# Three visits of the first filter product for two graphs in place of two visits for each graph

## The diff under test

- The gaussians of two graphs stand side by side (`gau` has 2 x 640 columns), and so do their hidden values. The first product of the two graphs is made in three visits, of 512, 384 and 384 columns: the first in slot 4 of the even step, the others in slots 4 and 8 of the odd step.
- The filters of a graph begin one pair of tiles later (slot 0 of step b+3, before slot 8 of step b+2), and the sum after them too.
- The relu of the first layernorm moves from ScalarE to GpSimd, as max(x - mean, 0); the factor 1/deviation is applied later, by row, as ScalarE copies `rf` out of PSUM in two instructions in place of one.
- The limits are tested two steps earlier at the end. The steps of each engine are written out as even and odd steps in the same order.

```diff
-        gau = sb("gau", [P, HALF])
-        ex = sb("ex", [P, T])
-        hid = [sb(f"hid{k}", [P, T]) for k in range(2)]
+        gau = sb("gau", [P, 2, HALF])
+        ex = sb("ex", [P, 2, 4 * P])
+        hid = sb("hid", [P, 2, T])
...
         def filter_tile(b, t):
 
-            return (b + -2, t - 8) if t >= 8 else (b + -3, t + TILES - 8)
+            return b + -3, t
 
         def scatter_tile(b, t):
 
-            return (b + -3, t - 2) if t >= 2 else (b + -4, t + TILES - 2)
+            return (b + -3, t - 4) if t >= 4 else (b + -4, t + TILES - 4)
...
-        FLAGS_STEP = NB + 3
+        FLAGS_STEP = NB + 1
...
-        ROUNDS = [slice(0, 3 * P), slice(3 * P, HALF)]
-        ROUND_SLOT = [4, 6]
+        VISITS = [(0, 4), (4, 7), (7, 10)]
+
+        def e_column(u):
+
+            return u % 2 * (TILES // 2) + u // 2
...
-            def first_product(e, c):
-
-                if c == 0:
-                    pe.wait_ge(S["gau_d"], e.n + 1)
-                    rows, pairs = e.n + 2, e.pair + 2 + e.p2
-
-                    pe.wait_ge(S["erow_d"], min(rows, NB))
-                    pe.wait_ge(S["oo_d"], min(pairs, NB // 2))
-                wait(pe, S["ex_d"], 2 * e.n + c)
+            def first_product(b, c, k):
+
+                start, stop = VISITS[k]
+                pe.wait_ge(S["gau_d"], 2 * c + (2 if k else 1))
+                if k < 2:
+
+                    pe.wait_ge(S["erow_d"], min(b.n, NB))
+                    pe.wait_ge(S["oo_d"], min(b.pair + 1 + b.p2, NB // 2))
+                wait(pe, S["ex_d"], 3 * c + k)
+                flat = gau[:, :, :].rearrange("p g n -> p (g n)")
                 for s in range(2):
-                    part = ROUNDS[c]
-                    last = mm(psX[:, s, 0:part.stop - part.start], W1T[s * NG:(s + 1) * NG, :],
-                              gau[s * NG:(s + 1) * NG, part])
+                    last = mm(psX[:, s, 0:(stop - start) * P], W1T[s * NG:(s + 1) * NG, :],
+                              flat[s * NG:(s + 1) * NG, start * P:stop * P])
                     last.then_inc(S["x_d"], 1)
...
+            def features_out(q):
+                c = q.pair
+                act.wait_ge(S["rfp"], c + 1)
+                act.wait_ge(S["rs1_d"], c + 1)
...
+                for k in range(2):
+                    last = a(rf[q.pp][:, k, :], psA[:, k, :], ACT.Copy, scale=rs1[:, k:k + 1])
+                last.then_inc(S["rf_d"], 1)
...
+            def centred(f):
+
+                c = f.pair
+                pool.wait_ge(S["mv1_d"], 2 * c + 2)
+                wait(pool, S["h1_d"], 2 * c)
+                g.tensor_scalar(tt1[:, 1], mv1[:, :, 0], -1.0, None, ALU.mult).then_inc(S["ng1_d"], 1)
+                g.tensor_scalar(tt1[:, 0], mv1[:, :, 1], EPS, None, ALU.add).then_inc(S["ve1_d"], 1)
+                pool.wait_ge(S["ng1_d"], c + 1)
+                wait(pool, S["h1Tp"], c)
+                for k in range(2):
+                    g.tensor_scalar(h1[:, k, :], xin[f.pp][:, k, :], tt1[:, 1, k:k + 1], 0.0, ALU.add, ALU.max)\
+                     .then_inc(S["h1_d"], 1)
```

More of the change, by code:

```diff
@@ L245, in build, with bank_free @@
                       ("hn2", lambda b: b + -Z1_STEP, "hn_c2", 1, 1)]]
[L247 to L256, removed]
+        def bank_free(pe, s, use):
+            uses = [(step, *u) for step in range(2) for u in BANK_USES[step]]
+            at = [u[1] for u in uses].index(use)
+            first = next(b for b in (Batch(n) for n in range(-6, NB + 10))
+                         if b.p2 == uses[at][0] and uses[at][2](b).n == s.n)
+            for back in range(1, 20):
+                turn, i = divmod(at - back, len(uses))
+                step, _, pair_of, read, per, add = uses[i]
+                used = pair_of(Batch(first.n - first.p2 + 2 * turn + step))
+                if used.within(NB):
+                    pe.wait_ge(S[read], per * used.pair + add)
@@ L379, in both @@
                 return last
[L381 to L426, removed]
+            def psX_free(b):
+                wait(pe, S["ex_d"], 3 * (b.pair - 1) + b.p2)
+            def edge_rows(b, m):
+                pe.wait_ge(S["w_d"], TILES * m.n + TILES)
+                wait(pe, S["oo_d"], min(prep_pair(b).pair, NB // 2))
+                wait(pe, S["erow_d"], m.n)
+                psX_free(b)
+                nc.tensor.transpose(psE, eT[m.p4][:, :], ident).then_inc(S["et_d"], 1)
@@ new lines, in offsets, with adjacency @@
+            def offsets(b, q):
+                wait(pe, S["oo_d"], q.pair)
+                pe.wait_ge(S["deg_d"], q.pair + 1)
+                if (b + -2).within(NB):
+                    pe.wait_ge(S["erow_d"], b.n - 1)
+                psX_free(b)
+                mm(psO[:, 0:2], upper_s[:, :], deg[:, :])
+                mm(psO[:, 2:4], upper[:, :], deg[:, :]).then_inc(S["offs_d"], 1)
+            def adjacency(q):
+                pe.wait_ge(S[f"a_in{q.pp}"], 16 * q.half + 16)
+                bank_free(pe, q, "adjT")
+                both(lambda k: nc.tensor.transpose(psA[:, k, :], adjin[q.pp][:, k, :], ident)).then_inc(S["adjTp"], 1)
@@ L445, in rest_products @@
[L445 to L449, removed]
+                else:
+                    pe.wait_ge(S["st_d"], 2 * d + 1)
+                bank_free(pe, s, f"hn{n}")
+                both(lambda k: mm(psA[:, k, :], hs[n - 1][:, k, :], adjT[d % RING][:, k, :])).then_inc(S[f"hn_p{n}"], 1)
@@ new lines, in layer, with expands @@
+            def layer(s, n):
+                pe.wait_ge(S[f"hn_c{n}"], s.pair + 1)
+                bank_free(pe, s, f"z{n}")
+                both(lambda k: mm(psA[:, k, :], hnT[:, k, :], lw)).then_inc(S["z_p"], 1)
+            def expands(b, t):
+                e, u = filter_tile(b, t)
+                if b.within(NB):
+                    operands(b, t)
+                if b.within(NB) or e.within(NB):
+                    wait(pe, S["w_d"], min(TILES * b.n + t - 2, TILES * NB))
+                if e.within(NB):
+                    wait(pe, S["msg_d"], TILES * e.n + u - 2)
+                if b.within(NB):
+                    expand(b, t)
+                    expand(b, t + 1)
@@ new lines, in filter_pair, with scatter_pair, even_step @@
+            def filter_pair(b, t):
+                e, u = filter_tile(b, t)
+                if e.within(NB):
+                    filters(b, t, e, u)
+                    filters(b, t + 1, e, u + 1)
+            def scatter_pair(b, t):
+                e, u = scatter_tile(b, t)
+                if e.within(NB):
+                    scatter(e, u)
+                    scatter(e, u + 1)
+            def even_step(b):
+                q, m = prep_pair(b), b + -1
+                s_e, s_2 = b + -E_STEP, b + -Z2_STEP
+                expands(b, 0)
+                filter_pair(b, 0)
+                if s_e.within(NB):
+                    into_features(s_e)
+                scatter_pair(b, 0)
+                expands(b, 2)
+                filter_pair(b, 2)
+                if m.within(NB):
+                    edge_rows(b, m)
+                if s_2.within(NB):
+                    layer(s_2, 2)
+                scatter_pair(b, 2)
+                expands(b, 4)
+                if (b + -2).within(NB):
+                    first_product(b, (b + -2).pair, 0)
+                filter_pair(b, 4)
+                if q.within(NB):
+                    adjacency(q)
+                scatter_pair(b, 4)
+                expands(b, 6)
+                filter_pair(b, 6)
+                if q.within(NB):
+                    ranks(q)
+                scatter_pair(b, 6)
+                expands(b, 8)
+                filter_pair(b, 8)
+                if s_e.within(NB):
+                    neighbours(s_e, 1)
+                scatter_pair(b, 8)
@@ new lines, in odd_step @@
+            def odd_step(b):
+                f, q, m = rf_pair(b), prep_pair(b), b + -1
+                s_d, s_1 = b + -D_STEP, b + -Z1_STEP
+                expands(b, 0)
+                filter_pair(b, 0)
+                if s_1.within(NB):
+                    layer(s_1, 1)
+                scatter_pair(b, 0)
+                expands(b, 2)
+                filter_pair(b, 2)
+                if m.within(NB):
+                    edge_rows(b, m)
+                if q.within(NB):
+                    offsets(b, q)
+                if f.within(NB):
+                    transposed(f)
+                scatter_pair(b, 2)
+                expands(b, 4)
+                if (b + -2).within(NB):
+                    first_product(b, (b + -2).pair, 1)
+                filter_pair(b, 4)
+                if s_d.within(NB):
+                    into_hidden(s_d)
+                scatter_pair(b, 4)
+                expands(b, 6)
+                filter_pair(b, 6)
+                if f.within(NB):
+                    features(f)
+                scatter_pair(b, 6)
+                expands(b, 8)
+                if (b + -2).within(NB):
+                    first_product(b, (b + -2).pair, 2)
```

(156 more changed lines are left out.)

431 lines of the change are left out of this document (176 added, 255 removed).

## The computation

```python
def _L0(r, e, A, W1, b1, W2, b2, Wa, Wd1, bd1, Wd2, bd2):      # e = A = adj
    diff = e[:, :, :, None] - offsets                            # 64 offsets
    g = jnp.exp(coeff * diff * diff)
    h = ssp(jnp.einsum('bijg,fg->bijf', g, W1) + b1)             # the first filter product
    Wf = jnp.einsum('bijf,gf->bijg', h, W2) + b2                 # the second
    rf = jnp.einsum('bjd,fd->bjf', r, Wa)
    y = jnp.einsum('bjf,bijf->bif', rf, Wf * A * A)
    ...                                                          # two dense layers
def _L1(x, adj, W, b):  # twice: h = swish((adj @ h) @ W + b)
    ...
h = relu(layernorm(x)); x = x + _L0(h, adj, adj, ...)
h = relu(layernorm(x)); x = x + _L1(h, adj, ...)
```

## Baseline

| | us |
|---|---|
| device time, median of three (lowest to highest) | 810.05 (809.74 to 811.11) |
| the profiled execution, its own time | 811.0 |
| its span | 808.8 |
| TensorE (PE) busy | 768.6 (95%) |
| TensorE weight loads (PEld) busy | 668.5 (83%) |
| VectorE (DVE) busy | 655.4 (81%) |
| ScalarE (ACT) busy | 671.2 (83%) |
| GpSimd (POOL) busy | 292.9 (36%) |
| chain that ended last, share on PE | 92% |

### Its profile

One profiled execution on the slowest core, in us unless ns is written; L12 is line 12 of the kernel. 1 busy time (PEld: TensorE's weight loads), 2 busy tenths in 40 slices (PEclk: granted clock), 3 DMA queues, 4 the chain that ended last, 5 costly groups with the idle time before them and its releaser, 6 DMA issues.

```text
span 808.8 us, 20766 instructions
## 1 busy us (share of the span) xinstructions
PE 768.6 (95%) x5638; PEld 668.5 (83%) x5638; DVE 655.4 (81%) x2865; ACT 671.2 (83%) x1377; POOL 292.9 (36%) x579
## 2 busy tenths in 40 slices
PE   3799999999999999999999999999999999999972
PEld 2678888888888898888889888888888898888761
DVE  3678888988888889888888888888888888888662
ACT  2577888888898888889888888998888889888853
POOL 3432444324344442433444233344433334432110
PEclk9899999999999999999999999999999999999995
DMA  3111121122121112112211221211021111111100
GB/s 107 47 38 53 54 61 33 53 60 61 38 60 61 41 44 60 61 39 60 60 49 36 61 61 39 60 60 56 29 61 60 54 44 54 48 29 43 54 7 13
DMA packets 46880, 40.66 MB, mean 50 GB/s; under 512 B 4784, under 2 KB 38192, under 8 KB 46768
## 3 DMA queue, kind: packets, MB, share of 16 engines
q1 hardware_dynamic: 46768, 39.35, 16.5%
HBM read 34.81 MB, written 4.52 MB: 49 GB/s over the span
## 4 chain that ended last, share of the span: by engine, by line
PE 92%; DVE 2%; ACT 2%; DMA 1%; issue 1%; POOL 0%; SPq 0%; ACTq 0%; DVEq 0%; POOLq 0%
PE psT L321 44%; PE psY L321 19%; PE psM L321 14%; PE psX L321 12%; PE psM L413 1%; PE psM L402 1%; PE psX L389 1%; DMA cst<-in_packed 1%; DMA eb<-edge_values 0%; DVE Wsc L520 0%; ACT KG L768 0%; DVE msg L528 0%; DVE zs L561 0%; DVE zsig L565 0%; ACT zexp L741 0%
## 5 line engine op out<-in xcount | busy, mean ns | idle before, releaser
L321 PE MATMUL psT<-parts,Q 128*128 128x384 f32 (+1 forms) x1280 | 269.6, 333 | 6.1 <-DVE Wsc L520 4.0
L520 DVE SCALAR_TENSOR_TENSOR Wsc<-KG,cst,psT 128x128 f32<-128x128 f32 x640 | 195.5, 343 | 64.1 <-ACT KG L768 64.0
L321 PEld LDWEIGHTS psT<-wT,hid 128*128 128x128 f32 x1280 | 168.6, 190 | 56.9 <-issue 56.1
L321 PE MATMUL psT<-wT,hid 128*128 128x128 f32 x1280 | 207.9, 285 | 1.0 <-DVE msg L528 0.4
L321 PEld LDWEIGHTS psT<-parts,Q 128*128 128x128 f32 x1280 | 194.0, 193 | 11.3 <-DVE Wsc L520 4.3
L321 PE MATMUL psY<-Wsc,msg 128*128 128x128 f32 x1280 | 196.7, 276 | 0.0
L768 ACT ACTIVATE KG<-psT 128x512 f32<-128x512 f32 x320 | 188.9, 590 | 8.4 <-PE psT L321 7.7
L528 DVE SCALAR_TENSOR_TENSOR msg<-psT,eT,KG 128x128 f32<-128x128 f32 x640 | 193.6, 344 | 1.4 <-PE psT L321 1.3
L321 PEld LDWEIGHTS psY<-Wsc,msg 128*128 128x128 f32 x1280 | 170.9, 192 | 1.6
L864 POOL TENSOR_SCALAR tt<-mv 128x2 f32<-128x2 f32 x64 | 17.6, 275 | 380.9 <-DVE mv L510 378.5
L715 ACT ACTIVATE ex<-psX,cst 128x768 f32<-128x768 f32 (+1 forms) x128 | 100.3, 784 | 9.4 <-PE psX L321 8.9
(11 more groups left out here) (89 smaller groups left out, 1132.4 us busy)
## 6 DMA issues: line engine op xcount, KB each, us to landing
eb<-edge_values SPq DMA_DIRECT2D x128, 160.0 KB, 3.1
xin<-in_x SPq DMA_DIRECT2D x32, 128.0 KB, 3.0
adjin<-in_adj SPq DMA_DIRECT2D x32, 128.0 KB, 3.1
xpost<-in_x SPq DMA_DIRECT2D x32, 128.0 KB, 2.9
out<-res SPq DMA_DIRECT2D x32, 128.0 KB, 2.9
edge_values<-erow SPq DMA_DIRECT2D x64, 5.0 KB
cst<-in_packed SPq DMA_DIRECT2D x1, 582.5 KB, 4.1
iota<-in_slots SPq DMA_DIRECT2D x1, 320.0 KB, 4.8
```

Of the source, the lines that this page charges most:

```text
L321: return nc.tensor.matmul(o, a, b, start=start, stop=stop)
L520: v.scalar_tensor_tensor(Wsc[b.p4][:, t * P:(t + 1) * P], KG[b.p4][:, t, 0, :], tcol[:, t:t + 1], psT[:, bank(b, t), 1, :], ALU.is_equal, ...
```

## Expected

TensorE, busy for all 200 us of the middle, was taken to bound the kernel. From 810.05 us, 12.8 us for the saved visit came off and 2 us for lateness and drain were added: about 799 us, range 794 to 806.

## Timing with the edit

Run time went down by 1.1%.

The changed kernel takes 800.74 us (median of four runs, 800.27 to 801.73), the kernel before 809.91 us beside it. The ratio is 0.9885, with a 95% interval of 0.9873 to 0.9898: about 9.2 us less.

The account below looks back on a forecast made before the run.

Parts of the forecast that it names:

- A visit costs 0.40 us besides its columns.: On TensorE, entering and leaving the half-height products of each visit was said to cost about 0.40 us beyond its columns.
- 32 pairs times 0.40 us, all on the path: On TensorE, one visit of four goes with the columns unchanged, so the kernel was to gain 12.8 us.
- VectorE is busy for 10.65 us of an even step of about 10.9; lateness may cost 0 to 3 us.: In the shortened even step VectorE is nearly full; lateness carried into the odd step was put at 1 us in all.
- The strongest way to the other side.: Odd step, slot 8: a 768-column Exp before the last tiles' copy delays expansions 0.5 us a pair, 16 us, ending about 815.
- The relu's move was put off the path: The relu and ScalarE's shorter work were said to lie off the path; GpSimd, busy 5.58 us of an even step, has room.
- the 1 us forecast: At the end, the drain's one more pair of filter tiles was to cost about 1 us, against a little from earlier limit tests.

## Afterwards

### Why the prediction was right in its number and wrong in its reason

**The measured outcome and its cause.** The kernel went from 809.9 to 800.7 us by two effects of opposite sign. With the rest of the change kept, but four visits a pair of graphs in place of three, the kernel took 794.8 us. So the rest of the change (the later filters, a visit in a later slot, the relu on GpSimd) is worth 15.3 us, from the 810.1 us of the kernel before beside it: it takes away waits of TensorE that its busy time hides. The saved visit, on top of it, costs 5.9 us, as it brings back more waiting than it saves work. The saved visit without the rest was not run, so these are the prices in this order. The lengths of a pair of steps, in us, in the middle of each trace (a late start is what a product's weights come later than they do where nothing waits):

| | before | four visits, the rest changed | three visits, the rest changed |
|---|---|---|---|
| pair of steps | 23.47 | 23.00 | 23.14 |
| its visits | 3.80 | 3.78 | 3.37 |
| its late starts | 0.61 | 0.01 | 0.59 |
| all else | 19.06 | 19.21 | 19.18 |

So between the first and the last kernel the work in the visits shrank by 0.43 us, and the waiting stayed as large as it was, in other places: 0.26 us in the even step and 0.36 in the odd one before, 0.59 and nothing after.

**Forecast: 799 us, 794 to 806; measured: 800.7.** Number and side came out, by two errors that cancel: 12.8 us were forecast for the saved visit, which cost 5.9 us, and the other parts, put at about nothing, brought 15.3. That this adds up near the forecast is luck: the waits that went, 0.60 us a pair, and those that came, 0.58, happen to be alike.

**"A visit costs 0.40 us besides its columns."** This holds as a length of TensorE's work. Measured from one set of weight loads to the next, four visits take 3.80 us a pair of graphs before and three take 3.37 after, 0.43 us less. It comes from going in and out of the products at half height: with the same product at full height, half of its weights zero, the gap in front of the visit went from 0.19 us to nothing. The visit as a whole grew from 1.05 to 1.29 us then, since the two halves no longer ran side by side, and the kernel took 833.2 us. Its columns explain all of those 1.29 us (0.43 for 128), so at full height nothing is paid besides them.

**"32 pairs times 0.40 us, all on the path": this step failed.** It took TensorE to be without waits, because the windows showed it busy for 200 of 200 us. The starts of the weight loads show otherwise. Summed over 23 pairs in the middle, TensorE started products late by 0.61 us a pair before the change, by 0.59 after it, and by 0.01 with four visits and the rest of the change. So with the rest in place three visits have 0.41 us less work a pair and 0.58 more waiting, and nothing of the saving reached the time. The opening note of the Trainium skill's page "Perfetto Trace Analysis" calls matmul busy time "a bad metric, because matmuls are pipelined", and names the busy share of the weight loads in its place. This case's traces agree with the warning, with 0.6 us of waits a pair under a busy time of 100%. Here the waits show in the distances between the starts of the weight loads.

**What made the kernel faster.** Two parts, by the lengths of the steps. In the odd step the second visit moved from slot 6 to slot 8. Before, its Exp stood ahead of ScalarE's copy of rf out of PSUM, and TensorE's neighbour product waited for that copy. With four visits and only this visit put back in slot 6, the kernel took 800.7 us for 794.8 and the odd step 11.91 us for 11.68. So this place alone accounts for 5.9 of the 15.3 us. The later filters are what allows slot 8, by the program's order; a run with the later filters alone was not made. In the even step, before against four visits in the same slots, the length fell from 11.56 to 11.32 us. In the trace of before a VectorE operation of 1280 columns (Q) ran 1.32 us there beside a subtract of GpSimd, and 0.94 in the changed kernel and with four visits. VectorE's copy of the ranks came right behind it, and the neighbour product writes the bank that this copy reads. GpSimd and then VectorE, before:

```profile
413.18 0.74 POOL L857 TENSOR_TENSOR parts<-adjT,parts 128x256 fp32r<-128x256 f32 x1
```

```profile
413.28 1.32 DVE L545 TENSOR_SCALAR Q<-Qdist,oo 128x1280 fp32r<-128x1280 uint16 x1
414.52 0.41 DVE L596 CAST rank<-psM 128x256 f16<-128x256 f32 x1
```

The late starts of this step were 0.26 us a pair before and 0.01 with four visits, which is the 0.24 us. That they went because Q became shorter is read from these rows and was not tested alone.

**Where the saved visit went.** Against the kernel with four visits, the even step lost one of its two visits (0.63 us less of TensorE: 1.90 to 1.27), and the odd step's two grew by 0.22 us (from 384 and 256 columns to twice 384). The odd step paid in full, 11.68 to 11.89 us. The even step got 0.07 of its 0.63 us, 11.32 to 11.25. TensorE reached the later slots earlier, while ScalarE had an Exp of 1024 columns (1.10 us, for 0.88 at 768) in front of one of the copies that VectorE's list entries need, and a Ln (1.14 us for 0.93) in front of the next; the next expansions wait for the entries and the messages behind them. VectorE waited 0.51 us for the first of these copies and was busy without a break from there to the end of the second stall. With half the columns of this Exp and Ln left out and TensorE's visit as it was, the even step fell to 10.78 us and the kernel took 788.5 us. So the link is ScalarE's chain around the wide visit; the run shortened Exp and Ln together, so the share of each stays open.

**"VectorE is busy for 10.65 us of an even step of about 10.9; lateness may cost 0 to 3 us."** The stretch was right, the engine and the size were not. With VectorE's statistics cut to 8 of 128 columns the kernel took 799.6 us, and the even step did not shrink, though VectorE's busy time in it fell by 0.28 us. The size follows from two runs: three visits are 32 x 0.41 = 13.1 us shorter than the four of the kernel of 794.8 us (3.37 us a pair for 3.78), and the kernel is 5.9 us slower, so some 19 us were given back, not 1.

**"The strongest way to the other side."** It named the Exp in slot 8 of the odd step. That slot is a part of the gain: TensorE starts nothing late there. The danger was real one step further on, in the even step's wide Exp. With the copy put ahead of that Exp the kernel took 815.9 us, since Exp, norm and Ln then stood together before the next copy.

**The ends, and the relu.** The relu's move was put off the path. In the steps it is: with the relu back on ScalarE they have the same lengths. The kernel took 801.9 us, about 1 us more and near the scatter of the runs, with the first edge row 0.9 us later. The changed kernel also comes to its last edge row 9.6 us earlier than before, and the rest of the span after it is 0.3 us shorter, so the drain lost nothing like the 1 us forecast. By the eleventh edge row the kernel with four visits is 3.1 us ahead of the kernel before, and the changed one 1.85 us; how the first steps gain was not studied.

### What to carry to other kernels

A busy TensorE is not one that never waits: take the distances between the starts of its weight loads, find the usual one for each pair of neighbours, and add up what exceeds it, before pricing any saving on it. Merging work into fewer, larger pieces makes the consumer's pieces larger too, and takes work out of one stretch of the schedule; ask what stands behind the larger piece in the consumer's order, and whether the shortened stretch still covers it. When a change has several parts, put back each part alone: here the part in the title cost 5.9 us, and the parts around it, which looked like bookkeeping, brought 15.3 together.

### What the runs showed of the hardware

Two products of 64 partitions each, on the two halves of the array, run side by side: 384 columns cost 1.05 us as a half-height pair, of which 0.40 are for going in and out, and 1.29 us as two full-height products. The instructions of the half-height pair, 534 ns each in the mean, all four lie within 0.92 us. The Trainium skill, "TensorE: Matmul & The Clock Gate", section "Why this matters for your kernels", says that products of few rows on distinct row groups run concurrently. The trace agrees in the columns' share (about 0.65 for 1.29 us) and shows the 0.40 us beside it.

VectorE's Q and GpSimd's operations get in each other's way, and who pays depends on the order. Before, Q took 1.32 us in the even step with GpSimd's subtract beside it; its usual length is 0.94. After, Q takes 0.94 there, and GpSimd's cast of the adjacency into parts, beside it, takes 925 ns in the mean, where it took 396. In both traces the one that started first kept its usual length. That is what the exclusive lock on the port pair that the two share would do, in the Trainium skill's page "SBUF — State Buffer", section "SBUF: two separate sides": by it the one that starts first has the pair for the whole instruction. But the second one needed only 0.68 us of its usual 0.94 (Q, before) and 0.25 of its usual 0.40 (the cast, after) once the first had ended, so a part of it was not held up. No run here tests this alone.
